# Where the short tiles of an expert mixture stand in a group of 19

**Profile.** How to read it: one execution, slowest core, us unless ns; L and a number is a source line. 1 busy time by engine, 2 the same in 40 slices (tenths; PEclk the granted TensorE clock), 3 DMA queues, 4 the chain that set the end, 5 groups by cost and what they waited for, 6 DMA issues and landing times.

```text
span 1020.1 us, 26403 instructions
## 1 busy us (share of the span) xinstructions
PE 811.4 (80%) x8444; PEld 625.3 (61%) x8444; DVE 732.3 (72%) x2193; ACT 488.8 (48%) x938; POOL 563.5 (55%) x632
## 2 busy tenths in 40 slices
PE   2472599999898997888889898887998998999600
PEld 1461478778776785655556555555787886888500
DVE  5588866778777765589789857766677775888255
ACT  4724466333434364656767664534763332444211
POOL 4472325572556463787787467763345714555274
PEclk9995599999999999999999989988999998999855
DMA  9063644664665511112222122325445647664443
GB/s 330 40 213 100 181 110 139 157 198 115 142 155 148 134 53 40 48 39 51 52 55 52 36 55 71 127 74 136 103 136 158 199 118 151 158 163 137 132 142 108
DMA packets 181497, 121.31 MB, mean 119 GB/s; under 512 B 119669, under 2 KB 171129, under 8 KB 180857
## 3 DMA queue, kind: packets, MB, share of 16 engines
q1 hardware_dynamic: 168098, 85.00, 31.8%
q0 software_dynamic: 12288, 33.57, 10.7%
q10 hardware_dynamic: 984, 1.07, 0.3%
HBM read 49.32 MB, written 45.61 MB: 93 GB/s over the span
## 4 chain that ended last, share of the span: by engine, by line
PE 43%; DVE 20%; issue 14%; POOL 11%; ACT 5%; DMA 3%; SPq 3%; DVEq 0%; ACTq 0%; POOLq 0%
PE banks L2069 4%; PE banks L2052 4%; PE banks L2070 4%; PE banks L2054 4%; PE banks L2071 4%; PE banks L2053 4%; POOL slots_in L670 3%; PE banks L2161 3%; POOL area L758 3%; SPq L579 2%; POOL stds L678 2%; PE banks L2163 2%; PE banks L2162 2%; PE banks L2276 2%; PE banks L2028 2%
## 5 line engine op out<-in xcount | busy, mean ns | idle before, releaser
L678 POOL TENSOR_TENSOR stds<-vare,expo 128x4 f32<-128x4 f32 x76 | 80.8, 1063 | 207.4 <-DVE vare L1037 207.1
L2052 PE MATMUL banks<-area,w1h 128*128 128x256 f16 (+1 forms) x608 | 160.8, 269 | 6.9 <-ACT area L1586 5.8
L2053 PE MATMUL banks<-area,w1h 128*128 128x256 f16 (+1 forms) x608 | 160.8, 269 | 0.0
L2054 PE MATMUL banks<-area,w1l 128*128 128x256 f16 (+1 forms) x608 | 160.8, 269 | 0.0
L2069 PE MATMUL banks<-w2all,area 128*128 x560 | 153.4, 274 | 3.9 <-DVE area L1051 3.7
L2070 PE MATMUL banks<-w2all,area 128*128 x560 | 153.3, 274 | 0.0
L2071 PE MATMUL banks<-w2all,area 128*128 x560 | 152.9, 273 | 0.0
L1051 DVE SCALAR_TENSOR_TENSOR area<-banks,area 128x512 f16<-128x512 f32 (+1 forms) x152 | 98.1, 645 | 67.4 <-ACT area L1593 66.9
L1593 ACT ACTIVATE area<-banks 128x512 f16<-128x512 f32 (+1 forms) x152 | 84.7, 557 | 112.3 <-PE banks L2054 111.4
L670 POOL DMA_INDIRECT slots_in<-area,spos x96 | 101.9, 1061 | 39.9 <-issue 26.8
L805 POOL TENSOR_TENSOR area<-area 128x512 f16<-128x512 f32 x64 | 80.7, 1272 | 77.5 <-ACT area L1815 77.3
(11 more groups left out here) (306 smaller groups left out, 2198.0 us busy)
## 6 DMA issues: line engine op xcount, KB each, us to landing
slots_out<-area SPq DMA_DIRECT2D x140, 128.0 KB, 2.0
area<-slots_in SPq DMA_DIRECT2D x64, 256.0 KB
X<-in_L_attn_x_dram SPq DMA_DIRECT2D x8, 512.0 KB, 8.3
slots_in<-zrow SPq DMA_DIRECT2D x16, 256.0 KB, 3.6
area<-area SPq DMA_DIRECT2D x256, 16.0 KB
out_dram<-X SPq DMA_DIRECT2D x32, 128.0 KB, 2.6
area<-slots_in SPq DMA_TRANSPOSE x140
area<-in_L_ffn_w_dram SPq DMA_DIRECT2D x4, 512.0 KB, 11.3
```

Of the source, the lines that this page charges most:

```text
L678: pool.tensor_tensor(stds[:, p % R_SD], vare[:, p % 2].unsqueeze(2).to_broadcast([P, 2, 2]), expo[:, :].unsqueeze(1).to_broadcast([P, 2, 2 ...
L2052: pe.matmul(o, w1h[c][m][:, bass.ds(e, 1), :], a[:, c], start=(c == 0), stop=False)
L2053: pe.matmul(o, w1h[c][m][:, bass.ds(e, 1), :], a[:, KC + c], start=False, stop=False)
L2054: last = pe.matmul(o, w1l[c][m][:, bass.ds(e, 1), :], a[:, c], start=False, stop=(c == KC - 1))
```

**Starting point.**

| what | before |
|---|---|
| median of 3 runs | 1024.23 us (1018.48 to 1025.08) |
| profiled execution, its time | 1021.81 us |
| its span | 1020.1 us |
| TensorE busy | 811.4 us (80%) |
| VectorE busy | 732.3 us (72%) |
| ScalarE busy | 488.8 us (48%) |
| GpSimd busy | 563.5 us (55%) |
| mean granted TensorE clock | 0.926 |

**Reference program.**

```python
def _L0_ffn_ref(h, router_w, rn_g, rn_b, w1, ln_g, ln_b, w2, on_g, on_b):
    h_norm = layer_norm(h, rn_g, rn_b)
    g = jax.nn.softmax(jnp.einsum('bsd,ed->bse', h_norm, router_w), axis=-1)
    top2_w, top2_idx = jax.lax.top_k(g, 2)
    top2_w = top2_w / (jnp.sum(top2_w, axis=-1, keepdims=True) + EPS_GATE)
    hid = jnp.einsum('bsd,edh->bseh', h, w1)
    hid = jax.nn.relu(layer_norm(hid, ln_g, ln_b))
    expert_out = jnp.einsum('bseh,ehd->bsed', hid, w2)
    ...
    out = jnp.sum(top2_out * top2_w[..., None], axis=-2)
    return layer_norm(out, on_g, on_b)
x = L0_attn_x                      # (2, 2048, 256), 4 experts, 512 hidden
x = x + 0.5 * _L0_ffn_ref(_layernorm(x, axis=-1), ...)
x = x + _L0_attn_ref(_layernorm(x, axis=-1), ...)
x = x + 0.5 * _L0_ffn_ref(_layernorm(x, axis=-1), ...)
```

**Modification.** The three short tiles of a group move from steps 0, 1 and 2 to steps 4, 9 and 14. The tables are each written in four copies for the long tiles and one strided copy for the short ones, in place of two copies each. A clearing of `var` at the start is dropped. The number of tiles, their rows and the products computed are as before.

```diff
+    SHORT = (4, 9, 14)
...
         def halves(p):
-            return 1 if p % NJ < SINGLES else 2
+            return 1 if p % NJ in SHORT else 2
...
-                    row = (J - SINGLES) * S2 + k * P if J >= SINGLES else PAIRS * S2 + J * P
+                    row = (J - sum(q < J for q in SHORT)) * S2 + k * P
+                    if J in SHORT:
+                        row = PAIRS * S2 + SHORT.index(J) * P
...
             step = Steps(dve, dve_done)
-            step(dve.memset(var[:, :, :], 0.0))
...
-                dve.tensor_copy(etab[:, b, SINGLES:NJ], esum[:, 0:PAIRS])
-                dve.tensor_copy(etab[:, b, 0:SINGLES], single[:, 0])
-                dve.tensor_copy(rtab[:, b, SINGLES:NJ], isum[:, 0:PAIRS])
-                dve.tensor_copy(rtab[:, b, 0:SINGLES], single[:, 1]).then_inc(r_tab, 1)
+                for tab, of_pairs, of_singles in ((etab, esum, single[:, 0]), (rtab, isum, single[:, 1])):
+                    for k, lo, hi in zip(range(SINGLES + 1), (-1,) + SHORT, SHORT + (NJ,)):
+                        dve.tensor_copy(tab[:, b, lo + 1:hi], of_pairs[:, lo + 1 - k:hi - k])
+                    last = dve.tensor_copy(tab[:, b, SHORT[0]:SHORT[-1] + 1:5], of_singles)
+                last.then_inc(r_tab, 1)
```

**Predicted.** The prediction took TensorE as close to full in the expert stages, idle where the chain from variance to first layer is not fed. Its terms, 6 + 1 - 1, made about 6 us faster: 1018 us, range 1010 to 1025 us.

**Outcome.** Slower: a run takes 0.58% more time than it did.

The changed kernel takes 1027.41 us (median), the kernel before 1023.57 us beside it. The ratio is 1.0058, with a 95% interval of 1.0032 to 1.0084: about 6 us slower, of which the interval leaves 3.3 to 8.6 us. The ratio is taken over the fast runs of both kernels (one of the kernel before, at 1634.31 us, is not among them) and is not the quotient of the two medians, which lie 3.8 us apart.

What follows compares the result with a forecast made beforehand.

Steps and rivals of the forecast that it cites:

- The hand-over to the last group: Start of each half's second group: long tiles cover the wait for gathers and powers; 6 of 7.3 us counted as gained.
- The start: Before the first transposes: a longer first tile fills TensorE's 5.26 us hole with about 2 us of work, about 1 lost back.
- The short tiles in the middle: Tenth and fifteenth tiles, beside four GpSimd scatters and a power: a lead of nearly one tile hides most; 1 us lost in all.
- The added table copies: Writing the tables in more copies: counted as costing under 1 us.
- The way to the other side: If TensorE already follows GpSimd in the scatters, four short tiles lose 3 us each: 12 us against 7, time 1029 us.

**Why the forecast of 6 us faster came out as 6 us slower.**

**The main cause** is the seam between the attention and the third group of 19 tiles, which the prediction's sum, 6 + 1 - 1 us gained, did not contain: it put the cost of long first tiles behind the attention at nothing. Before, the first three tiles there were short; now all three are long. The rows of the first one can only be loaded once the last scatter of its group has landed, and nothing else is left for TensorE but the attention's last chunks. From the last projection but two to the first layer of the group it took 12.8 us before and 19.4 us after; in the six kernels with two or three long tiles first in that group it took 17.6 to 19.4 us, in the two kernels with three short ones 12.8 and 13.1 us. Of the 6.7 us, 2.0 us are the longer wait for the first rows (2.39 us for 0.35), about 1.8 us the same projections and products at half clock behind it (2.07 and 1.91 us for 1.13 and 1.05, in the timeline's own lines), and the rest was not split further; the additional Gram products, variances and loads lie in it.

Two timed kernels bear on it. With two of the three short tiles put back in front of the third group, the kernel took 1025.89 us and the changed one 1030.24 us beside it (ratios 1.0020 and 1.0057 to the kernel before): 3.8 us of the 5.8 lost. In the traces of the two the seam is 3.5 us shorter and the rest of that group 0.5 us. With the places moved in the first and third group alone the kernel was 9.5 us slower; the parts of its trace outside the attention grew by 11.0 us, and the seam is 5.1 us of them, more than any other part (3.1 us in those two groups themselves, 1.8 and 0.3 us in the second and fourth, 0.7 us before the first).

That the clock follows how busy TensorE was lately is what the Trainium skill states ("TensorE: Matmul & The Clock Gate", section "What's actually happening"); the trace agrees, with 1.00 granted until the wait and 0.50 to 0.52 from 695 to 701 us behind it.

**The hand-over to the last group, counted as 6 us gained: right.** TensorE stood 4.1 us between 849 and 855 us and worked at half clock until 858 us; after, it is busy 3.00 of 3 us in each window there. With the short tiles moved in the second and fourth group alone the kernel took 1019.19 us, beside 1024.66 us: by the ratio of 0.9953 it is 4.8 us faster, interval 1.5 to 8.1 us. This holds both hand-overs and what the short tiles cost later in those groups, so the term is about as counted and rightly explained.

**The start, counted as 1 us gained: not seen as such.** The wait before the first transposes is 5.50 us and was 5.26 us, and the first layer began 1.5 us later. The longer tiles did use idle time behind it: at the fifth tile TensorE was 5.9 us behind the kernel before, though it had done the work of three half tiles more, some 9 us by the prediction's count. That lead was spent again before the group ended.

**The short tiles in the middle, counted as 1 us lost: too small, and the wrong engine was named.** The prediction looked at GpSimd's scatters. Beside the short tenth tile of the first group, where they run, TensorE makes up 2.6 us on the kernel before, most of the some 3 us counted for half a tile. It then waits for VectorE at the thirteenth tile, where VectorE writes the tables of the next group. Before:

```profile
199.89 0.28 PE L2028 MATMUL banks<-gramh,area 128*128 x1 [2.55 <-DVE var L1032]
```

and after:

```profile
203.05 0.28 PE L2031 MATMUL banks<-gramh,area 128*128 x1 [4.21 <-DVE var L1035]
```

The added table copies, counted as under 1 us, are a small part of that: with the copies written the new way but the short tiles of the first and third group left first, this wait was 2.75 us for 2.55 in the first group and 2.94 us for 2.34 in the third. At the end of the groups TensorE waits for VectorE and for the next group's first rows: the 17th and 18th first layers of the third group are 10.1 us apart, 6.4 before.

Between their first and their last first layer the first and third group took 267.0 us together before, and 270.1 us with the places moved in them alone, 3.1 us more. With the places moved in the second and fourth group alone it was 269.4 us, 2.4 us more, since a long tile of the next group is loaded and multiplied at their end. The changed kernel, which has both, took 274.3 us in one execution and 271.6 us in a second one, 7.3 and 4.6 us more. So the middle costs 3 us or more and not 1. In the first of these two executions it is more than the seam (7.3 us beside 6.7), in the second less (4.6 beside 6.3); its part in the measured time was not timed by itself. Making VectorE's additions of the output norm's offsets at the end of these groups short, or writing the rows of zeros behind the next group's slots earlier, left the time at 1027.45 and 1027.62 us, one run of each, as the changed kernel's 1027.41: each wait had the other beside it.

**The way to the other side** was given as 1029 us, by short tiles that TensorE can't pass because GpSimd scatters beside them. The time came close to that number, but not by that way, so the agreement is chance.

**The sum.** The loss with the places moved in the first and third group alone was 9.5 us, the gain in the other two 4.8 us; the difference, 4.7 us, lies within the interval of the change, 3.3 to 8.6 us. The step that failed was to ask only of the places where short tiles had hurt, and not of the one where they had helped: the sum had no term for the start of the third group behind the attention, and the runs showed 4.8 to 6.7 us there.

**The wait at the seam and the last scatter.** The ten traces differ in when the last scatter lands beside the attention's work. With short tiles first the wait for the first rows was 0.22 and 0.35 us where the scatter landed 0.6 us ahead of the last projection but two, and 0.37 us where it landed 0.6 us behind it. With a long tile first it was 1.31 and 1.74 us where the scatter landed 0.6 us ahead, and 2.21 to 2.39 us where it landed 0.5 to 0.8 us behind. So a short first tile hides the time of the landing and a long one does not.

What stays open: what sets that time, which differs between kernels whose attention is the same; whether a single long tile at the seam would lose the clock too with a late landing; and why the kernel with one long tile there measured 1.0047 when its seam grew by 1.3 us only, and the one with two 1.0018 when its seam grew by 4.8 us. The attention in their traces was 6 us longer than before, which other kernels' traces show too, so one trace of each does not settle it.

**What to carry to other kernels.**

A short tile is good where the pipeline starts from nothing that could be loaded ahead, and a long one where a slow chain beside it has to be covered; when all groups share one order of tiles, look at each seam of the program by itself. The best of the kernels timed here moves the short tiles only in the groups that gather, 0.9953 for 1.0058. Before counting what a moved tile brings at its old place, ask what it spared there: at this seam the rows ahead of the first product were waited for, and the wait cost the clock as well.

**What the runs showed of the hardware that was not expected.**

- A wait of TensorE of 2.39 us was followed by some 7 us at half clock (0.52 and 0.50 granted from 695 to 701 us in the changed kernel), one of 2.31 us by a shorter stretch (0.73 and 0.70 granted from 703 to 709 us with the places moved in groups 0 and 2 alone), and behind one of 1.74 us, with the offsets made small, the projections still took 2.08 us, while behind one of 1.31 us they kept their 1.13 us.
- One transposing load of 128 rows mostly keeps the SyncE queue for 1.2 to 1.3 us at the seam (the first one of the group 2.24 and 2.29 us in two of the ten traces), a plain load of 256 rows for 0.40 to 0.53 us. From the landing of the last scatter to the first Gram product it took 3.7 to 4.7 us with one transposing load for the first tile and 5.5 to 6.0 us with two.
- The attention, whose instructions are the same in all kernels, took from 309.7 to 316.1 us in one execution each of ten kernels.
